# Spreading the queries of sixteen heads: four row groups of TensorE side by side, copied bank by bank

## The chip, the cores and the metric

The kernel runs on all 8 cores of one Trainium2 chip. Cores 0 to 3 are one die and work on batch element 0, cores 4 to 7 on batch element 1; the four cores of an element do the same work with the columns of the model width turned round, and each writes its own 32 of the 128 output columns. No core waits for another. The metric is the device time in microseconds of the slowest core; smaller is better.

## The reference, cut to what matters

The whole program is two blocks of attention, attention and feed-forward layers on x (2 x 128 x 128) with a context of 2048 rows. The change lies in the fourth layer, a cross attention with 16 heads of 8 columns (D = 128, 128 queries, 2048 keys):

```python
q = _split_heads(query @ wq_k + wq_b, H)          # query = layernorm(x), H = 16, dh = 8
k = _split_heads(key_in @ wk_k + wk_b, H)
v = _split_heads(value @ wv_k + wv_b, H)
logits = jnp.einsum('bhqd,bhkd->bhqk', q, k) / jnp.sqrt(jnp.asarray(dh, q.dtype))
logits = logits + neg[:, None, :, :]
attn = jax.nn.softmax(logits, axis=-1)
attn = attn * group_prob[:, None, :, :]
out = jnp.einsum('bhqk,bhkd->bhqd', attn, v)
```

## The kernel before, in words

Every engine has its own instruction list, written out by hand in its order; semaphores with constants tie them together. PSUM is one tensor `ps` of 8 banks of 512 f32 columns.

**Keys.** Each f32 key and query value is carried as a sum of three bf16 parts, so that the scores can be bf16 matmuls. `keys` holds, for each head, 56 rows in partitions 0 to 55 (the first 1024 keys) and 64 to 119 (the other 1024): 8 plus 48 rows of key parts, in the order that makes the products of parts. They reach it by a trip through memory (`save_keys`, `load_keys`).

**Queries.** The projection (L1020) leaves the queries of all heads with their 128 columns in the partitions: head i in partitions 8i to 8i + 7. VectorE adds the bias, scales them (L710) and splits them into the three parts `q_split` (L711 to L716). `spread_queries` (L1022 to L1032) brings each head's 8 rows to the 56 rows of both halves, repeated as `keys` needs them: three accumulating matmuls a head, one for each part, in which `spread[rows, r, j, :]` (32 partitions x 128, ones and zeros, laid out by POOL from `select` at L336 to L344) is the stationary operand and `q_split[rows, r, :]` (32 x 128) the moving one. With i = 4g + j, head i lies in row group g (partitions 32g to 32g + 31) at place j. Four heads that follow each other are therefore in the same row group. They are spread in five groups, QUERY_GROUPS, each into one bank of QUERY_BANKS (3 to 7), and ScalarE copies each bank's columns in one instruction to `queries` (bf16; L441 to L445): head 0, heads 1 to 3, then three times four heads. The last group's copy stands behind the first exponential.

**Scores.** `scores(i)` (L1034 to L1051) multiplies `queries` and `keys` of head i: 2 halves x 2 tiles of 64 rows, 512 columns each, into banks 0 to 3. VectorE adds the mask and finds the row minimum in one instruction of 2048 columns (`mask_scores`, L737), ScalarE takes the exponential of the 2048 columns (`exponentials`, L449), TensorE turns them in four quarters of four 128 x 128 transposes (`transpose_quarter`, L1068), into banks 4, 5 and 7 by turns. VectorE multiplies two quarters by the group probabilities straight from PSUM (`by_group`, L747), ScalarE copies two out (L458) for POOL to multiply (L363). `weigh_values` (L1087) sums over the keys, with four column groups of 32 side by side, and `gather_heads` turns the result back.

TensorE's order from L1099 on is: matmuls on ones (`keep_busy`, each matmul of two f32 records), `spread_queries(0)`, `(1)`, `scores(0)`, `spread_queries(2)`, `(3)`, `(4)`, `scores(1)`, `keep_busy("first exponentials", 6)`, and then for each head i: three quarters of i, `scores(i + 2)`, the fourth quarter, and half of a `weigh_values`. Scores of head i wait for the mask instruction of head i - 1, since both use banks 0 to 3.

**Ahead of it.** In the second layer TensorE computes `v0_psum` (L991), which ScalarE copies (L428), and then L994; VectorE forms x[2] (L666) and normalises it (L550 to L556), with POOL's power (L325) in between; TensorE transposes xn (L895), VectorE copies it (L560), and TensorE projects router and first layer (L1000, L1001). Beside that chain TensorE projects the values of the 16-head attention by quarters (`project_values`, L981) and ScalarE copies them (`copy_values`, L401). `third` is the packed tensor with `wq1` and `wq1_b`; `wob` a 128 x 128 buffer that is last read by L933.

Inputs are loaded by SP's queue at the start, in the order start, ctx_t, mask0, first, ctx_r, second, slots, third, mask1, g_t.

Of the kernel before, what the change touches and what calls it, by code (L numbers as in the profile page):

```python
# [12 lines left out]
ALU = mybir.AluOpType  # L13
ACT = mybir.ActivationFunctionType
# [6 lines left out]
B, N, D, T = 2, 128, 128, 2048  # L21
# [4 lines left out]
HEADS, DH = 16, 8  # L26
PARTS = 3
# [18 lines left out]
QUERY_GROUPS = ((0,), (1, 2, 3), (4, 5, 6, 7), (8, 9, 10, 11), (12, 13, 14, 15))  # L46
QUERY_BANKS = (3, 4, 5, 6, 7)

BUSY = {"loads": 8, "context": 6, "gates": 2, "queries' rows": 5, "query parts": 3, "first exponentials": 2,  # L50
# [39 lines left out]
q1_psum q_parts qr_psum queries_ready  # L90
# [28 lines left out]
def build(nc, a, out, k_dram):  # L119
    with ExitStack() as ctx:  # L120
# [11 lines left out]
        ident = w["ident"]  # L132
# [73 lines left out]
        mn = cols[:, 72:78]  # L206
        d_max, d_sum = cols[:, 40:48], cols[:, 56:64]
# [168 lines left out]
        def _(act):  # L376
# [51 lines left out]
            act.activation(t0[:, :], ps[:, 7, 0:N], ACT.Copy).then_inc(s["v0_ready"], 1)  # L428
            copy_values(2)
            act.wait_ge(s["logits_max"], 1)  # L430
# [10 lines left out]
            def copy_queries(n):  # L441
                first, last = QUERY_GROUPS[n][0], QUERY_GROUPS[n][-1]
                act.wait_ge(s["qr_psum"], n + 1)
                act.activation(queries[:, first:last + 1, :].rearrange("p h n -> p (h n)"),  # L444
                               ps[:, QUERY_BANKS[n], first % 4 * N:(last % 4 + 1) * N], ACT.Copy).then_inc(s["queries_ready"], 1)  # L445

# [20 lines left out]
            for n in range(4):  # L467
                copy_queries(n)
            exponentials(0)
            copy_queries(4)  # L470
# [63 lines left out]
        def _(dve):  # L534
# [134 lines left out]
            normalise(x[2], 2, lambda: third_part(1, 1))  # L669
            embedding_statistics(0, 1)  # L670
# [39 lines left out]
            link(dve.tensor_scalar(t0[:, :], ps[:, 5, 0:N], w["wq1_b"], -S1_SCALE, ALU.add, ALU.mult))  # L710
# [178 lines left out]
        def _(pe):  # L889
# [101 lines left out]
            mm(ps[:, 7, 0:N], xt, write_read[:, :], start=True, stop=True).then_inc(s["v0_psum"], 1)  # L991
            pe.wait_ge(s["v0_ready"], 1)
            pe.wait_ge(s["sm_ready"], 1)
            mm(ps[:, 6, 0:N], t1[:, :], t0[:, :], start=True, stop=True).then_inc(s["ro_psum"], 1)  # L994
            project_values(2)
# [23 lines left out]
            pe.wait_ge(s["third_in"], 16)  # L1019
            mm(ps[:, 5, 0:N], w["wq1"], xt, start=True, stop=True).then_inc(s["q1_psum"], 1)  # L1020

            def spread_queries(n):  # L1022

                for i in QUERY_GROUPS[n]:
                    g, j = i // 4, i % 4
                    rows = slice(32 * g, 32 * g + 32)
                    for r in range(PARTS):
                        if i == 0:
                            pe.wait_ge(s["q_parts"], r + 1)
                        ins = mm(ps[:, QUERY_BANKS[n], j * N:(j + 1) * N], spread[rows, r, j, :], q_split[rows, r, :],  # L1030
                                 start=(r == 0), stop=(r == PARTS - 1))
                ins.then_inc(s["qr_psum"], 1)  # L1032

            def scores(i):  # L1034
# [6 lines left out]
                for n, heads in enumerate(QUERY_GROUPS):  # L1041
                    if i == heads[0]:
                        pe.wait_ge(s["queries_ready"], n + 1)
# [9 lines left out]
            def transpose_quarter(i, q):  # L1053
# [6 lines left out]
                elif not before:  # L1060
                    pe.wait_ge(s["queries_ready"], {4: 2, 5: 3, 7: 5}[bank])
# [42 lines left out]
            for n in range(2, 5):  # L1104
                spread_queries(n)
            scores(1)
            pe.wait_ge(s["queries_ready"], 4)
            keep_busy("first exponentials", 6)
# [231 lines left out]
```

## Time and profile before

| what | us |
|---|---|
| median of 3 runs (lowest, highest) | 154.61 (154.29, 155.29) |
| the profiled execution, its own time | 154.91 |
| span of its slowest core, 7 | 153.0 |
| spans of the other cores | 150.3 to 151.8 |
| busy in the span: TensorE / VectorE / ScalarE / GpSimd | 138.0 / 110.5 / 90.0 / 55.8 |

The span runs from the first to the last instruction of a core, and the views give times from its start. PE is TensorE's matmuls, PEld its weight loads, DVE VectorE, ACT ScalarE, POOL GpSimd, SP the engine whose queue issues the DMAs.
### The profile page before, as it was taken

To read this page: it belongs to the slowest core of one execution; us is meant where nothing else is said; L and a number is where in the kernel's file an instruction comes from. 1 tells how busy PE (TensorE), PEld (TensorE's weight loads), DVE (VectorE), ACT (ScalarE), POOL (GpSimd) and SP (SyncE) were. 2 spreads that over 40 slices of the span, in tenths; PEclk is the share of its full clock that TensorE was granted. 3 is DMA by queue.
4 is the path that set the end of the run, shared out by engine and by line. 5 is a ranking of instruction groups with operands and counts; after the bars stand their busy time and mean duration, and the time that the engine had idled before them with its cause. 6 is when DMAs were issued, how large, how long until landed. Compare 5 with 4: busy or idle time off the path is not lost.

```text
span 153.0 us, 2912 instructions; the slowest of 8 cores (150.3 to 153.0 us)
## 1 busy us (share of the span) xinstructions
PE 138.0 (90%) x1098; PEld 95.7 (63%) x1098; DVE 110.5 (72%) x249; ACT 90.0 (59%) x148; POOL 55.8 (36%) x65
## 2 busy tenths in 40 slices
PE   7799998668968999799999999999998868999993
PEld 7693588465854775466666656666857656464552
DVE  0515687776467588999999999999555446989852
ACT  3805496924612776999898989898810312954440
POOL 4105000220013936576666667676793110000000
PEclk9999999955697559999999999999999999999999
DMA  5999999936388888999400000000995000000000
GB/s 138 244 281 335 298 327 352 360 94 178 95 160 174 146 173 208 375 318 312 163 0 4 0 0 6 0 2 4 214 219 120 0 0 0 0 0 4 0 2 9
DMA packets 5438, 20.32 MB, mean 133 GB/s; under 512 B 944, under 2 KB 1072, under 8 KB 4400
## 3 DMA queue, kind: packets, MB, share of 16 engines
q1 hardware_dynamic: 5424, 20.13, 46.9%
q8 instruction: 9, 0.15, 0.4%
q14 instruction: 5, 0.04, 0.1%
HBM read 18.54 MB, written 1.59 MB: 132 GB/s over the span
## 4 chain that ended last, share of the span: by engine, by line
PE 75%; DVE 8%; issue 8%; ACT 3%; DMA 2%; POOL 2%; POOLq 0%; DVEq 0%
PE ps L1068 20%; PE ps L1087 10%; PE ps L1049 6%; PE ps L1183 4%; PE ps L900 3%; PE ps L921 3%; PE ps L1030 3%; PE ps L955 2%; PE ps L981 2%; PE ps L926 2%; DMA start<-in_start 2%; PE ps L1192 2%; POOL rstd L325 2%; PE ps L1203 2%; PE ps L1160 1%
## 5 line engine op out<-in xcount | busy, mean ns | idle before, releaser
L363 POOL TENSOR_TENSOR weighted<-pc,g_t 128x512 f32<-128x512 f32 x30 | 37.8, 1283 | 20.1 <-ACT pc L458 20.1
L737 DVE CUSTOM_DVE_ANT_0 lg<-ps,mask 128x2048 f32<-128x2048 f32 x16 | 36.6, 2290 | 4.8 <-PE ps L1049 4.3
L1068 PEld LDWEIGHTS ps<-start,lg 128*128 128x128 f32 x256 | 28.7, 145 | 13.1 <-issue 7.5
L1068 PE MATMUL ps<-start,lg 128*128 128x128 f32 x256 | 35.9, 287 | 0.9 <-ACT lg L449 0.9
L449 ACT ACTIVATE lg<-lg,cols 128x2048 f32<-128x2048 f32 x16 | 32.1, 2004 | 7.8 <-DVE cols L737 7.7
L747 DVE TENSOR_TENSOR weighted<-ps,g_t 128x512 f32<-128x512 f32 x34 | 21.8, 683 | 1.7 <-PE ps L1068 1.7
L325 POOL TENSOR_TENSOR rstd<-ve,minus_half 128x1 f32<-128x1 f32 x6 | 4.1, 679 | 37.3 <-DVE ve L552 37.3
L900 PE MATMUL ps<-ones 128*128 128x128 f32 x90 | 16.5, 339 | 1.0 <-POOL ones L328 1.0
L1087 PE MATMUL ps<-weighted,v 128*32 128x256 f32 x256 | 16.7, 384 | 0.0
L458 ACT ACTIVATE pc<-ps 128x512 f32<-128x512 f32 x30 | 16.1, 583 | 0.5 <-PE ps L1068 0.5
L900 PEld LDWEIGHTS ps<-ones 128*128 128x128 f32 x90 | 15.0, 249 | 1.8 <-POOL ones L328 1.0
L1049 PE MATMUL ps<-keys_space,queries 56*128 56x512 bf16 x64 | 11.0, 426 | 0.4 <-DVE cols L737 0.4
L1087 PEld LDWEIGHTS ps<-weighted,v 128*32 128x32 f32 x256 | 6.9, 109 | 5.4 <-issue 2.0
L444 ACT ACTIVATE queries<-ps 128x512 bf16<-128x512 f32 (+2 forms) x5 | 2.5, 510 | 7.4 <-PE ps L1030 7.4
L895 PE MATMUL ps<-start,xn 128*128 128x128 f32 x6 | 2.3, 378 | 4.7 <-DVE xn L556 4.7
L519 ACT ACTIVATE weighted<-ps 128x256 f32<-128x256 f32 x8 | 3.1, 384 | 5.6 <-PE ps L1192 5.6
L981 PEld LDWEIGHTS ps<-second,context 128*128 128x128 f32 x32 | 5.6, 263 | 1.0 <-issue 1.0
L981 PE MATMUL ps<-second,context 128*128 128x128 f32 x32 | 5.8, 348 | 0.0
L409 ACT ACTIVATE lg<-lg,cols 128x512 f32<-128x512 f32 x4 | 3.2, 804 | 3.6 <-DVE cols L600 3.6
L1183 PE MATMUL ps<-context,lg 128*64 128x256 f32 x32 | 5.1, 395 | 0.0
L497 ACT ACTIVATE lg<-ps,cols 128x128 f32<-128x128 f32 x4 | 1.4, 366 | 6.3 <-DVE cols L812 6.3
L921 PE MATMUL ps<-context,t 128*128 128x512 f32 x8 | 5.0, 779 | 0.0
(238 smaller groups left out, 212.2 us busy)
## 6 DMA issues: line engine op xcount, KB each, us to landing
keys_space<-k_dram SPq DMA_DIRECT2D x24, 128.0 KB
early<-in_wu SPq DMA_DIRECT2D x1, 2048.0 KB, 9.4
context<-in_wg SPq DMA_DIRECT2D x1, 2048.0 KB, 16.8
keys_space<-in_bgu SPq DMA_DIRECT2D x2, 1024.0 KB, 10.7
k_dram<-saved SPq DMA_DIRECT2D x6, 256.0 KB, 5.5
context<-in_ctx_t SPq DMA_DIRECT2D x1, 1024.0 KB, 7.1
early<-in_mask SPq DMA_DIRECT2D x1, 1024.0 KB, 10.2
context<-in_ctx_r SPq DMA_DIRECT2D x1, 1024.0 KB, 14.1
```

The source lines that it names most:

```text
L363: pool.tensor_tensor(weights[i // 2 % 2][:, 4 * q:4 * q + 4, i % 2, :], pc[:, n % COPIES, :].rearrange("p (c n) -> p c n", c=4), g_t[:, 4 ...
L449: act.activation(ring[i % 3], ring[i % 3], ACT.Exp, bias=mn[:, i % 3:i % 3 + 1], scale=-1.0, accum_out=den1[:, i:i + 1]).then_inc(s["exp_r ...
L458: act.activation(pc[:, n % COPIES, :], ps[:, BANK[i, q], :], ACT.Copy).then_inc(s["pt_copied"], 1)
L737: dve.tensor_tensor_reduce(ring[i % 3], ps[:, 0:4, :].rearrange("p a n -> p (a n)"), mask1[:, :], 1.0, FAR, ALU.add, ALU.min, mn[:, i % 3: ...
L747: dve.tensor_tensor(weights[i // 2 % 2][:, 4 * q:4 * q + 4, i % 2, :], ps[:, BANK[i, q], :].rearrange("p (c n) -> p c n", c=4), g_t[:, 4 * ...
L900: mm(ps[:, bank, 0:128], ones[:, :], ones[:, :], start=True, stop=True)
L921: mm(ps[:, q, :], t0[:, :], ctx_t[:, q * 512:(q + 1) * 512], start=True, stop=True).then_inc(s["s0_psum"], 1)
L981: ins = mm(ps[:, q, n * 128:(n + 1) * 128], ctx_t[:, t:t + 128], w["wv1"], start=True, stop=True)
L1049: ins = mm(ps[:, 2 * tile + half, :], queries[rows, i, :], keys[rows, i, half * 512:(half + 1) * 512], start=True, stop=True)
L1068: ins = tp(ps[:, bank, n * 128:(n + 1) * 128], ring[i % 3][:, c * 128:(c + 1) * 128], ident)
L1087: ins = mm(ps[32 * j:32 * j + 32, VALUE_BANKS[g], 0:256], v[:, c, 32 * (i // 4):32 * (i // 4) + 32], weights[g % 2][:, c, :, :].rearrange( ...
L1183: ins = mm(ps[64 * j:64 * j + 64, bank + p % 2, 0:F1], slots_t[:, 2 * p + j, :], weight[:, 2 * p + j, :], start=True, stop=True)
```

## The change

The query weights are reordered on the chip: a permuted identity (`turn(ident)`) turns the bias in a matmul with one column, and a permuted copy of `wq1` (`turn(w["wq1"])`) takes its place in the projection. Head i now lies in row group i % 4 at place i // 4, so that heads 4j to 4j + 3 are one in each row group. They go to banks 4 to 7, head i to bank 4 + i % 4. Heads 4 to 15 are spread as one group of 36 matmuls, with the row group as the innermost loop, and wait for the copy of heads 1 to 3, whose banks they share. ScalarE copies head 0, heads 1 to 3 (128 columns from each of three banks), and then one bank after another (three heads, 384 columns, each), all ahead of the first exponential. TensorE waits for the first of these four copies and does three matmuls on ones ahead of the second scores ("second scores"); the two behind them go to bank 4 and no longer wait for a copy. `bias_turned` is one column of `cols`, `turned` is the buffer `wob`. The wait for `third` moves from the projection to ahead of L994, and ScalarE has one too.

```diff
+QUERY_GROUPS = ((0,), (1, 2, 3), tuple(range(4, HEADS)))
+QUERY_BANK = 4
+QUERY_TURN = {i: 1 if i == 0 else 2 if i < 4 else 3 + i % 4 for i in range(HEADS)}
-BUSY = {... "query parts": 3, "first exponentials": 2,
+BUSY = {... "query parts": 3, "second scores": 3, "first exponentials": 2,
...
             act.activation(t0[:, :], ps[:, 7, 0:N], ACT.Copy).then_inc(s["v0_ready"], 1)
+            def turn(columns):
+                act.activation(turned.rearrange("p (g j d) -> p g j d", g=4, j=4), columns.rearrange("p (j g d) -> p g j d", j=4, g=4),
+                               ACT.Copy).then_inc(s["turned_ready"], 1)
+            act.wait_ge(s["third_in"], 16)
+            turn(ident)
             copy_values(2)
+            act.wait_ge(s["turned_psum"], 1)
+            turn(w["wq1"])
             act.wait_ge(s["logits_max"], 1)
...
-            for n in range(4):
-                copy_queries(n)
+            act.wait_ge(s["qr_psum"], 1)
+            copy_queries(slice(0, 1), slice(QUERY_BANK, QUERY_BANK + 1), slice(0, N))
+            act.wait_ge(s["qr_psum"], 2)
+            copy_queries(slice(1, 4), slice(QUERY_BANK + 1, QUERY_BANK + 4), slice(0, N))
+            act.wait_ge(s["qr_psum"], 3)
+            for g in range(4):
+                copy_queries(slice(4 + g, HEADS, 4), slice(QUERY_BANK + g, QUERY_BANK + g + 1), slice(N, 4 * N))
             exponentials(0)
-            copy_queries(4)
...
             normalise(x[2], 2, lambda: third_part(1, 1))
+            dve.wait_ge(s["turned_psum"], 1)
+            step(dve.tensor_copy(bias_turned, ps[:, 5, 0:1]))
             embedding_statistics(0, 1)
...
-            link(dve.tensor_scalar(t0[:, :], ps[:, 5, 0:N], w["wq1_b"], -S1_SCALE, ALU.add, ALU.mult))
+            link(dve.tensor_scalar(t0[:, :], ps[:, 5, 0:N], bias_turned, -S1_SCALE, ALU.add, ALU.mult))
...
+            pe.wait_ge(s["third_in"], 16)
             pe.wait_ge(s["v0_ready"], 1)
             pe.wait_ge(s["sm_ready"], 1)
             mm(ps[:, 6, 0:N], t1[:, :], t0[:, :], start=True, stop=True).then_inc(s["ro_psum"], 1)
+            pe.wait_ge(s["turned_ready"], 1)
+            mm(ps[:, 5, 0:1], turned, w["wq1_b"], start=True, stop=True).then_inc(s["turned_psum"], 1)
             project_values(2)
...
-            pe.wait_ge(s["third_in"], 16)
-            mm(ps[:, 5, 0:N], w["wq1"], xt, start=True, stop=True).then_inc(s["q1_psum"], 1)
+            pe.wait_ge(s["turned_ready"], 2)
+            mm(ps[:, 5, 0:N], turned, xt, start=True, stop=True).then_inc(s["q1_psum"], 1)
             def spread_queries(n):
-                for i in QUERY_GROUPS[n]:
-                    g, j = i // 4, i % 4
-                    rows = slice(32 * g, 32 * g + 32)
+                if n == 2:
+                    pe.wait_ge(s["queries_ready"], 2)
+                for j in sorted({i // 4 for i in QUERY_GROUPS[n]}):
                     for r in range(PARTS):
-                        if i == 0:
+                        if n == 0:
                             pe.wait_ge(s["q_parts"], r + 1)
-                        ins = mm(ps[:, QUERY_BANKS[n], j * N:(j + 1) * N], spread[rows, r, j, :], q_split[rows, r, :],
-                                 start=(r == 0), stop=(r == PARTS - 1))
+                        for g in range(4):
+                            if 4 * j + g in QUERY_GROUPS[n]:
+                                rows = slice(32 * g, 32 * g + 32)
+                                ins = mm(ps[:, QUERY_BANK + g, j * N:(j + 1) * N], spread[rows, r, j, :], q_split[rows, r, :],
+                                         start=(r == 0), stop=(r == PARTS - 1))
                 ins.then_inc(s["qr_psum"], 1)
...
             scores(0)
-            for n in range(2, 5):
-                spread_queries(n)
+            spread_queries(2)
+            pe.wait_ge(s["queries_ready"], QUERY_TURN[4])
+            keep_busy("second scores", 4)
             scores(1)
-            pe.wait_ge(s["queries_ready"], 4)
-            keep_busy("first exponentials", 6)
+            keep_busy("first exponentials", 4)
```

The other lines of the change adapt the waits of `scores`, `transpose_quarter` and `weigh_values` to the new counts of `queries_ready`.

## Rows read from the trace of the kernel before

**Rows 1.** The cores: span and mean granted clock of TensorE

```profile
core 7: 153.0 us, clock 0.933
```

**Rows 2.** The page's row of the granted clock, 40 equal slices

```profile
PEclk9999999955697559999999999999999999999999
```

**Rows 3.** The chain of waits of core 7: start us, us, what

```profile
49.13 3.05 PE ps L1030 x34
52.19 0.97 PE ps L1049 x4
53.16 1.15 PE ps L900 x4
54.30 2.56 PE ps L1068 x12
56.87 0.98 PE ps L1049 x4
...
66.11 1.46 PE ps L1068 x12
67.57 0.54 PE ps L1049 x4
```

**Rows 4.** Timeline of ScalarE, core 7, 48 to 54 us: start, length, instruction

```profile
48.20 0.49 ACT L444 ACTIVATE queries<-ps 128x384 bf16<-128x384 f32 x1 [0.34 <-PE ps L1030]
...
51.39 0.60 ACT L444 ACTIVATE queries<-ps 128x512 bf16<-128x512 f32 x1 [0.24 <-PE ps L1030]
51.88 1.99 ACT L449 ACTIVATE lg<-lg,cols 128x2048 f32<-128x2048 f32 x1
53.78 0.19 ACT L449 ACTIVATION_READ_ACCUMULATOR lg<-lg,cols 128x1 f32 x1
```

**Rows 5.** Timeline of VectorE, core 7, 49 to 62 us

```profile
49.28 2.29 DVE L737 CUSTOM_DVE_ANT_0 lg<-ps,mask 128x2048 f32<-128x2048 f32 x1 [0.81 <-PE ps L1049]
...
53.20 2.29 DVE L737 CUSTOM_DVE_ANT_0 lg<-ps,mask 128x2048 f32<-128x2048 f32 x1 [1.61 <-PE ps L1049]
...
55.49 1.32 DVE L747 TENSOR_TENSOR weighted<-ps,g_t 128x512 f32<-128x512 f32 x2
57.87 2.29 DVE L737 CUSTOM_DVE_ANT_0 lg<-ps,mask 128x2048 f32<-128x2048 f32 x1 [1.06 <-PE ps L1049]
...
61.29 2.28 DVE L737 CUSTOM_DVE_ANT_0 lg<-ps,mask 128x2048 f32<-128x2048 f32 x1
```

**Rows 6.** Timeline of TensorE's matmuls, core 7, 48 to 52 us

```profile
48.10 1.04 PE L1049 MATMUL ps<-keys_space,queries 56*128 56x512 bf16 x4
49.06 3.12 PE L1030 MATMUL ps<-q_split,spread 32*128 32x128 bf16 x36
```

**Rows 7.** The page's groups: count, busy us, mean ns of one, idle before

```profile
L1087 PE MATMUL ps<-weighted,v 128*32 128x256 f32 x256 | 16.7, 384 | 0.0
```

**Rows 8.** Stretches of core 7: length, busy by engine (instructions), clock, DMA

```profile
45.70:47.70 2.00, 1.48 (x15) 1.04 (x15) 1.79 (x9) 0.12 (x1) 0.00 (x0) 1.00 0.82 165
47.80:49.80 2.00, 2.00 (x17) 0.97 (x15) 1.16 (x10) 0.55 (x2) 1.38 (x1) 0.50 0.93 182
...
55.90:57.90 2.00, 2.00 (x10) 0.83 (x9) 0.94 (x3) 2.00 (x3) 0.00 (x0) 0.50 0.80 168
58.10:60.10 2.00, 1.77 (x16) 1.48 (x14) 2.00 (x3) 0.61 (x2) 1.85 (x2) 1.00 0.86 190
```

The engines in these rows are PE, PEld, DVE, ACT and POOL, in this order.

**Rows 9.** The same of core 0, around its first stretch of low clock

```profile
30.50:32.50 2.00, 0.33 (x3) 0.14 (x3) 1.49 (x6) 0.60 (x1) 0.93 (x1) 1.00 0.26 97
32.70:34.70 2.00, 1.61 (x4) 0.93 (x4) 1.13 (x7) 0.11 (x1) 0.00 (x0) 0.50 0.34 75
...
37.30:39.30 2.00, 1.95 (x10) 1.55 (x9) 0.73 (x6) 1.06 (x3) 0.00 (x0) 0.50 0.06 21
39.50:41.50 2.00, 2.00 (x18) 1.92 (x18) 1.04 (x5) 1.21 (x2) 0.00 (x0) 1.00 0.75 203
```

**Rows 10.** The load of `third`, L256: issue, and time to landing

```profile
L256 SPq DMA_DIRECT2D third<-in_third x1: 442/442/442, 4.7 to 4.7; - x1
...
DMA to landing us min/median/max: 18.8/18.8/18.8
```

**Rows 11.** Timeline of core 7, 33 to 35 us

```profile
33.48 0.60 ACT L401 ACTIVATE v<-ps 128x512 f32<-128x512 f32 x1 [2.59 <-PE ps L981]
...
34.16 0.48 DVE L643 BATCH_NORM_STATS2 se_stats<-se 128x6 f32<-128x128 f32 x2
...
34.30 0.47 PE L895 MATMUL ps<-start,xn 128*128 128x128 f32 x1 [0.86 <-DVE xn L556]
...
34.81 0.29 DVE L560 COPY xnt<-ps 128x128 f32<-128x128 f32 x1 [0.17 <-PE ps L895]
```

More of the change, by code:

```diff
@@ L44 @@
 KEY_GROUPS = ((0, 1, 2, 3), (4, 5, 6, 7), (8, 9, 10, 11), (12, 13, 14, 15))
-QUERY_GROUPS = ((0,), (1, 2, 3), (4, 5, 6, 7), (8, 9, 10, 11), (12, 13, 14, 15))
-QUERY_BANKS = (3, 4, 5, 6, 7)
-BUSY = {"loads": 8, "context": 6, "gates": 2, "queries' rows": 5, "query parts": 3, "first exponentials": 2,
+QUERY_GROUPS = ((0,), (1, 2, 3), tuple(range(4, HEADS)))
+QUERY_BANK = 4
+QUERY_TURN = {i: 1 if i == 0 else 2 if i < 4 else 3 + i % 4 for i in range(HEADS)}
+QUERY_COPIES = 6
+BUSY = {"loads": 8, "context": 6, "gates": 2, "queries' rows": 5, "query parts": 3, "second scores": 3, "first exponentials": 2,
         "soft mixture's rows": 5, "normalised heads": 2, "output's rows": 2, "self attention's rows": 4,
@@ L89 @@
 h0_psum rl_psum logits_max router_exp gelu0_ready hw_ready ht_psum ht_first ht_ready f0_psum
-q1_psum q_parts qr_psum queries_ready
+q1_psum turned_psum turned_ready q_parts qr_psum queries_ready
 scores_psum scores_masked exp_ready pt_psum pt_copied pg_dve pg_pool pv_psum heads_copied heads_psum heads_summed
@@ L206, in build @@
         mn = cols[:, 72:78]
+        bias_turned, turned = cols[:, 91:92], wob[:, :]
         d_max, d_sum = cols[:, 40:48], cols[:, 56:64]
@@ L440, in _, with copy_queries @@
             act.activation(scratch[0], alpha, ACT.Exp)
[L441 to L445, printed above, removed]
+            def copy_queries(heads, banks, columns):
+                act.activation(queries[:, heads, :], ps[:, banks, columns].rearrange("p a (h n) -> p (a h) n", n=N), ACT.Copy)\
+                   .then_inc(s["queries_ready"], 1)
             def exponentials(i):
@@ L1040, in scores @@
                         pe.wait_ge(s[f"keys_in{n}"], 16 * 2 * (PARTS + 1))
-                for n, heads in enumerate(QUERY_GROUPS):
-                    if i == heads[0]:
-                        pe.wait_ge(s["queries_ready"], n + 1)
+                if i < 8:
+                    pe.wait_ge(s["queries_ready"], QUERY_TURN[i])
                 if i:
@@ L1060, in transpose_quarter @@
                 elif not before:
-                    pe.wait_ge(s["queries_ready"], {4: 2, 5: 3, 7: 5}[bank])
+                    pe.wait_ge(s["queries_ready"], QUERY_TURN[bank])
                 elif before[-1] in VIA_COPY:
@@ L1075, in weigh_values @@
                     pe.wait_ge(s["v_ready"], 2)
-                    pe.wait_ge(s["queries_ready"], 4)
+                    pe.wait_ge(s["queries_ready"], QUERY_TURN[6])
                 if half == 0 and g and VALUE_BANKS[g] == 6:
@@ L1103, in _ @@
             scores(0)
-            for n in range(2, 5):
-                spread_queries(n)
+            spread_queries(2)
+            pe.wait_ge(s["queries_ready"], QUERY_TURN[4])
+            keep_busy("second scores", 4)
             scores(1)
-            pe.wait_ge(s["queries_ready"], 4)
-            keep_busy("first exponentials", 6)
+            keep_busy("first exponentials", 4)
             for i in range(HEADS):
```

## Prediction

> **What bounds the kernel now.** I read the views in this order: the cores, the granted clock, the chain of waits, ScalarE's and VectorE's instructions, and then two stretches by clock. Core 7 is the slowest with 153.0 us [rows 1], so times below are its own, unless another core is named. The row of the granted clock has two low places, one around 31 to 41 us and one that begins near 48 and ends near 58 [rows 2]; the change lies in front of and inside the second. There the chain of waits is TensorE's almost without a break [rows 3]: 34 of the spreading matmuls (L1030) hold it for 3.05 us, then come the second head's scores (0.97), four matmuls on ones (1.15, two keep_busy matmuls of two records each), the first head's twelve transposes (2.56) and the third head's scores (0.98). At 57.87 VectorE's masking of head 2 takes the chain over. From there VectorE works without a pause: masks begin at 57.87 and 61.29, each 2.3 us long with 1.3 of L747 between them [rows 5]. So whatever moves the start of that mask at 57.87 moves all that follows, and I follow the change to that one instant.
>
> ScalarE stands close behind: its last copy before the first exponential begins at 51.39, and the exponential runs from 51.88 to 53.87 [rows 4]. Its sum is read out until 53.97, so the transposes could not begin before that; TensorE, through with its matmuls on ones, begins them at 54.1. Both are late at the same time, so neither alone gives anything.
>
> **The change part by part.** *Spreading heads 4 to 15.* The 36 matmuls take from 49.06 to 52.19 [rows 6]. An f32 transpose of 128 columns costs 0.213 at this clock (2.56 / 12 [rows 3]); half of that for bf16, 0.107, agrees with the scores, where two times 512 columns in a row take 0.97, or 0.12 for 128. One behind another the 36 would be 3.84 us. They take 3.1, which I put down to the places where the row group changes and the new group starts beside the old. After the change each four neighbours are in four row groups and four banks. Bounds: 9 steps of 0.107 with one matmul's 0.3 us of run-out, 1.25 us; or the 3.84 of no overlap at all. The nearest row is that of L1087, four column groups beside each other: 256 matmuls of 384 ns each in 16.7 us, 65 ns apiece [rows 7], so nearly four at once. I take 1.25.
>
> The Trainium skill (TensorE: Matmul & The Clock Gate, Part 3) gives 3.07 times for four row tiles with 512 columns. As an estimate from that page the 36 would take 3.84 / 3.07 = 1.25 and the run-out besides, 0.3 us more than I take. No row here shows four row groups at once.
>
> *Where this starts.* Heads 1 to 3 are spread side by side too, so the nine matmuls behind head 0 are out of the way some 0.3 us sooner; but the first scores wait for ScalarE's copy of head 0 as well, and I give them 0.1 us. Spreading then runs from 48.96 to 50.2. Its new wait, on the copy of heads 1 to 3, is over at 48.7 or before [rows 4], ahead of it.
>
> *ScalarE.* Two copies of 512 columns and one behind the exponential become four of 384 ahead of it. One of 384 takes 0.49 [rows 4]; in a row the next begins 0.1 before the end of the last (51.39 + 0.60 against 51.88), so four take 4 x 0.39. From 50.25 the exponential can start at 51.8, where it started at 51.88. The faster spreading is used up here. The copy that stood behind the exponential (53.87) goes, and nobody waited for it.
>
> The Trainium skill (TensorEngine Tiling (Array Packing), PSUM Bottleneck) warns that after such a speedup the copies out of PSUM may become the bottleneck. The rows agree: of some 2 us won in spreading, 0.1 is left for the exponential.
>
> *TensorE behind the spreading.* It now waits for the first of the four copies (50.25 + 0.49, 50.75) and does three keep_busy matmuls, six records. Four cost 1.15, and one more record at this clock 0.213, so six cost 1.58 and the second scores begin at 52.35. They began at 52.1: 0.25 later, since the first mask has long ended (49.28 + 2.29 [rows 5]). Two keep_busy matmuls stand behind them as before, and the transposes begin at 54.35, also 0.25 late. Queued behind the added wait are just these; VectorE waits for the scores, begins mask 1 at 53.45 and ends it at 55.75 [rows 5].
>
> *The clock.* It is at 1.00 until 47.7 and 0.50 from 47.8 to 57.9, and 1.00 from 58.1: low for 10.2 us [rows 8]. Core 0 shows another length, low from between 32.5 and 32.7 to between 39.3 and 39.5, 6.8 us [rows 9]. Ahead of both rises TensorE did full-width f32 work almost without a pause (2.00 of 2.00 with ten matmuls; 1.95 of 2.00). In 47.80 to 49.80 it was 2.00 of 2.00 busy as well, but with matmuls over 32 and 56 rows, and no rise followed for eight us. After the change the 32-row matmuls are over at 50.2, and from 50.75 on come keep_busy, scores on both halves of the array, keep_busy and transposes without a pause over 0.2 us. Before, such work began at 52.1. I take it that the low stretch gets the other length seen, 6.8 us, and ends at 54.6. From both sides: 58.0 as before, or a rise as soon as about 51.2.
>
> With a rise at 54.6: of the twelve transposes 1.2 are done at the low clock, 10.8 cost 0.122 each (twelve take 1.46 at the full clock [rows 3]), until 55.95; the third scores take 0.54 instead of 0.98 [rows 3], until 56.55. VectorE, free at 55.75, needs 1.32 for L747 and begins mask 2 at 57.1. Before: 57.87. That is -0.75, and the bound is now VectorE's own queue, so more clock alone would give nothing.
>
> *The early edits.* "third" is issued at 4.7 and lands 18.8 later, at 23.5 [rows 10], so the moved wait at about 31 costs nothing. The first turn (one 128x128 copy, 0.27) and the bias matmul fall into TensorE's idle 0.86 ahead of L895 at 34.30 [rows 11]: they move project_values(2) by up to 0.5. ScalarE idles 2.59 ahead of its copy at 33.48; the first turn falls into that, the second behind the copy, where the chain does not pass through ScalarE. Without that cover these would cost 0.5 and 0.3. VectorE's copy of the bias column stands between L556 and the statistics L643 (34.16 + 0.48 = 34.64), and L560 begins at 34.81 [rows 11]: slack 0.17, and a 128x1 instruction is 0.15. Where a core's transpose is faster, up to 0.1 shows. I take 0.05, bounds 0 and 0.15. The product with the turned weights costs what it did.
>
> **Sum.** -0.75 + 0.05 = -0.7 us. The profiled execution took 154.91 (span 153.0 and 1.9 around it): 154.2. The median shown is 154.61, 0.3 lower, which makes the prediction 153.9.
>
> **Rivals.** The times are set against the median, as the prediction is.
> 1. *The clock comes back at 58.0 as before.* For it: no row shows the full-width stretch mixed with scores and short pauses at just this place leading to a rise. Then the transposes from 54.35 take 2.56, the scores 0.98, and mask 2 begins at 58.1: +0.25, with the bias copy +0.3, that is 154.9.
> 2. *The row groups don't run together.* The 36 matmuls take 3.84 and end at 52.9 to 53.1; only then do four copies and three keep_busy matmuls start, which formerly stood beside or behind other work. The second scores begin at 55.2 and mask 1 at 56.3; it ends at 58.6, L747 at 59.9, mask 2 begins there: +2.1, 156.7. Every us over the 1.25 makes both the exponential and the keep_busy matmuls late by itself, so past about 2.0 us the kernel is slower than before, even with a rise at 54.6. Against it: the overlap at changes of row group and L1087.
> 3. *The clock comes back at about 51.2.* The second scores begin at 51.7, mask 1 at 52.3, the transposes with the exponential's end at 53.95 and are through at 55.4, the third scores at 55.95: mask 2 at 56.1, -1.75, 152.9. Against it: 32-row matmuls and a wait fill most of the time ahead.
>
> **How the numbers follow.** Forecast 0.57, rival 1 0.23, rival 2 0.10, rival 3 0.10. Forecast and rival 1 hold 0.80; with 0.5 of doubt on either side of them in copies and run-outs, the range is 153.2 to 155.3. One per cent, 1.5 us, is about what a measurement of this kernel tells from no change. Faster by more: rival 3, and 0.05 of the forecast's own spread, 0.15. Slower by more: rival 2, 0.10. Within: 0.75.
>
> **What would show it.** The 36 matmuls of L1030's successor within 1.3 us; four ScalarE copies of 384 back to back and the exponential right behind; second scores 0.2 to 0.3 us later against the first scores; a low stretch of 6.8 us on most cores; mask 2 about 9.1 us behind the start of the first scores (57.1 against 48.0), where it is 9.8 now (57.87 against 48.1). It is wrong if the clock stays low for 10.2 us, if the spreading takes over 1.5 us, or if the first exponential begins more than 0.5 us behind the end of the first mask.

## The result and the profile after

Over 12 runs of each on one chip, in turn, the changed kernel took 155.72 us and the kernel before 155.02. The ratio is 1.0068 [1.0036, 1.0101]: about 0.7% slower. A second comparison of the same two kernels (below) gave 1.0047 [1.0020, 1.0074]. The prediction, 153.9 us with a range to 155.3, had the sign wrong. The profiled execution took 155.69 us. In some executions the cores of a die ran at a further lowered clock; these are left out of the ratios, so that the one of experiment 1 rests on five executions, those of 5, 6 and 7 on four each, that of the changed kernel in 8 on three and the first run of experiment 3 on two, and in the profiles of 1 and 6 one pair of cores is not read.

The cores of that execution, as [rows 1] for before. Before, all eight lay within 2.7 us; now the fastest and the slowest are 5.7 apart:

```profile
core: us from the first to the last instruction, mean granted TensorE clock
...
core 3: 147.8 us, clock 1.000
core 4: 152.2 us, clock 0.921
...
core 6: 153.5 us, clock 0.936
core 7: 148.5 us, clock 0.992
```

The row of the granted clock of core 6, the slowest, as [rows 2]. The second low place, around 48 to 55 us, is shorter. A third, at 124 to 131, is new:

```profile
PEclk9999989995697589999999999999999995999999
```

The chain of waits of core 6, as [rows 3] (start, length, what held it). Its first scores begin at 48.09, those of core 7 before at 48.10, so the two can be laid over each other without a shift:

```profile
49.13 1.11 PE ps L1055 x36
50.26 0.50 ACT queries L457
50.80 1.65 PE ps L919 x6
52.45 0.97 PE ps L1073 x4
...
55.84 1.20 DVE weighted L766 x2
57.04 2.12 DVE lg L756
...
126.28 3.68 PE ps L1184 x16
129.96 1.72 PE ps L1189 x4
131.68 0.44 PE ps L1194 x4
```

The change did around 50 us what it should. L1055, the successor of L1030, holds the chain for 1.11 us and not 3.05, and the mask takes the chain over at 57.04. The same place of the chain of the kernel before, core 7, late in the kernel (L1160 is L1184 after, L1165 is L1189, L1170 is L1194):

```profile
127.22 2.05 PE ps L1160 x16
129.27 1.72 PE ps L1165 x4
130.99 0.44 PE ps L1170 x4
```

At 126.28 the changed kernel is still 0.94 us ahead. Then the 16 matmuls of the experts' scores take 3.68 instead of 2.05, and at L1194 it is 0.69 behind. So the loss comes in 20 matmuls that the change does not touch, 75 us after it.

TensorE, ScalarE and VectorE of core 6 around the change (start, length, engine, line, operation, tiles, count, and in brackets the idle time ahead with what ended it), as [rows 4 to 6]:

```profile
49.06 1.15 PE L1055 MATMUL ps<-q_split,spread 32*128 32x128 bf16 x36
50.80 1.65 PE L919 MATMUL ps<-ones 128*128 128x128 f32 x6 [0.60 <-ACT queries L457]
52.39 1.04 PE L1073 MATMUL ps<-keys_space,queries 56*128 56x512 bf16 x4
...
54.37 1.66 PE L1092 MATMUL ps<-start,lg 128*128 128x128 f32 x12
```

```profile
50.26 1.64 ACT L457 ACTIVATE queries<-ps 128x384 bf16<-128x384 f32 x4 [1.93 <-PE ps L1055]
51.76 2.02 ACT L462 ACTIVATE lg<-lg,cols 128x2048 f32<-128x2048 f32 x1
```

```profile
53.46 2.29 DVE L756 CUSTOM_DVE_ANT_0 lg<-ps,mask 128x2048 f32<-128x2048 f32 x1 [1.89 <-PE ps L1073]
...
56.96 2.28 DVE L756 CUSTOM_DVE_ANT_0 lg<-ps,mask 128x2048 f32<-128x2048 f32 x1
```

The spreading is 1.15 us long, the four copies follow at once and the exponential right behind them, at 51.76 (51.88 before). Mask 2 starts at 56.96, 8.87 behind the first scores; before it was 9.77.

Stretches of core 6, as [rows 8] (stretch, length, busy time and count of PE, PEld, DVE, ACT, POOL, granted clock, DMA share, GB/s). The low stretch that begins at 47.9 has ended between 54.6 and 54.8. TensorE is idle for most of 124.30 to 126.30, and from 126.4 on the clock is 0.50, the lower level of 1.2 GHz, until it is 1.00 (2.4 GHz) again by 129.9:

```profile
48.00:50.00 2.00, 1.91 (x40) 1.04 (x40) 1.25 (x8) 0.33 (x1) 1.48 (x1) 0.50 0.93 202
52.60:54.60 2.00, 2.00 (x10) 1.25 (x7) 1.14 (x1) 1.28 (x2) 2.00 (x1) 0.50 0.78 173
54.80:56.80 2.00, 2.00 (x18) 1.41 (x17) 2.00 (x5) 1.00 (x1) 0.01 (x1) 1.00 0.79 171
124.30:126.30 2.00, 0.35 (x3) 0.16 (x2) 0.91 (x4) 0.00 (x0) 0.55 (x1) 1.00 0.00 0
126.50:128.50 2.00, 2.00 (x11) 2.00 (x11) 0.46 (x2) 0.00 (x0) 0.00 (x0) 0.50 0.00 0
129.90:131.90 2.00, 2.00 (x9) 0.97 (x7) 1.87 (x3) 1.08 (x5) 0.00 (x0) 1.00 0.00 0
```

The same two places of the kernel before, core 7, 0.9 us later in the span. TensorE was just as idle and the clock stayed at 1.00:

```profile
125.20:127.20 2.00, 0.38 (x2) 0.14 (x1) 0.91 (x4) 0.00 (x0) 0.55 (x1) 1.00 0.00 0
127.30:129.30 2.00, 2.00 (x17) 2.00 (x18) 1.05 (x3) 0.16 (x1) 0.00 (x0) 1.00 0.00 0
```

This late fall is on cores 0, 1, 2 and 6 of the changed kernel (152.7, 151.2, 153.3, 153.5 us) and on no core of before. Core 4 has none, but its low stretch near 47 is still 10.2 us, and its mask 2 comes 9.57 behind the first scores. Core 5 has the low stretch of 6.8 us near 47 and no late fall, with the same idle time ahead of the same matmuls:

```profile
125.39 2.05 PE L1184 MATMUL ps<-t,se_t 128*128 128x128 f32 x16 [0.51 <-DVE t L825]
```

```profile
125.40:127.40 2.00, 2.00 (x17) 2.00 (x18) 1.11 (x3) 0.09 (x1) 0.00 (x0) 1.00 0.00 0
```

Cores 3 and 7 show a surprise of the other sign: near 47 their clock does not fall at all, mask 2 comes 7.87 behind the first scores, and they are through at 147.8 and 148.5. Not all of that comes from this place: the low stretch that the other cores have between 30 and 41 us is missing too, and their first scores begin at 45.08 and 45.84. Of the 5.7 us between core 3 and core 6, 3.0 are there before the first scores, 1.0 comes up to mask 2, and 1.6 is the late fall. A launch lasts as long as its slowest core, so none of that is seen in the time.

### The profile page after: what moved, and what is told of

Same layout as the page of the kernel before. It is cut to its first block, busy times and chain, and to the rows that moved or that the text cites. A ratio compares the mean times of both kernels' runs of the same rounds, so it can differ in the third digit from the quotient of the medians.

```text
span 153.5 us, 2937 instructions; the slowest of 8 cores (147.8 to 153.5 us)
## 1 busy us (share of the span) xinstructions
PE 136.6 (89%) x1106; PEld 94.6 (62%) x1106; DVE 110.4 (72%) x250; ACT 90.0 (59%) x151; POOL 55.8 (36%) x65
## 4 chain that ended last, share of the span: by engine, by line
PE 66%; DVE 10%; issue 9%; DMA 7%; ACT 4%; POOL 1%; SPq 1%; POOLq 0%; DVEq 0%
PE ps L1092 19%; PE ps L1111 10%; DMA early<-in_mask 7%; PE ps L1073 6%; PE ps L1207 4%; PE ps L974 3%; PE ps L919 3%; PE ps L1184 2%; PE ps L1000 2%; PE ps L1216 2%; PE ps L1227 2%; DVE lg L756 1%; POOL rstd L330 1%; PE ps L1258 1%; PE ps L1023 1%
## 5 line engine op out<-in xcount | busy, mean ns | idle before, releaser
L1092 PE MATMUL ps<-start,lg 128*128 128x128 f32 x256 | 35.0, 281 | 1.5 <-ACT lg L462 1.5
L1092 PEld LDWEIGHTS ps<-start,lg 128*128 128x128 f32 x256 | 27.7, 142 | 13.6 <-issue 6.7
L919 PE MATMUL ps<-ones 128*128 128x128 f32 x96 | 18.1, 345 | 1.6 <-POOL ones L333 1.0
L919 PEld LDWEIGHTS ps<-ones 128*128 128x128 f32 x96 | 16.3, 254 | 2.7 <-POOL ones L333 1.0
L1073 PE MATMUL ps<-keys_space,queries 56*128 56x512 bf16 x64 | 10.5, 410 | 0.3 <-ACT queries L457 0.3
L914 PE MATMUL ps<-start,xn 128*128 128x128 f32 x6 | 2.3, 378 | 4.8 <-DVE xn L573 4.8
L457 ACT ACTIVATE queries<-ps 128x384 bf16<-128x384 f32 (+1 forms) x6 | 2.3, 457 | 6.9 <-PE ps L1055 6.9
L392 ACT ACTIVATE early<-early,cols 128x512 f32<-128x512 int32 x3 | 1.9, 712 | 6.0 <-DMA early<-in_mask 6.0
L1000 PEld LDWEIGHTS ps<-second,context 128*128 128x128 f32 x32 | 4.8, 228 | 1.0 <-issue 1.0
L1000 PE MATMUL ps<-second,context 128*128 128x128 f32 x32 | 5.0, 314 | 0.0
L974 PEld LDWEIGHTS ps<-weighted,context 128*128 128x128 f32 x32 | 4.5, 217 | 0.6 <-issue 0.6
```

The source lines that it names most:

```text
L919: mm(ps[:, bank, 0:128], ones[:, :], ones[:, :], start=True, stop=True)
L974: ins = mm(ps[:, 6, 0:N], ctx_r[:, c, :], p0_t[:, c * 128:(c + 1) * 128], start=(c == 0), stop=(c == C - 1))
L1000: ins = mm(ps[:, q, n * 128:(n + 1) * 128], ctx_t[:, t:t + 128], w["wv1"], start=True, stop=True)
L1073: ins = mm(ps[:, 2 * tile + half, :], queries[rows, i, :], keys[rows, i, half * 512:(half + 1) * 512], start=True, stop=True)
L1092: ins = tp(ps[:, bank, n * 128:(n + 1) * 128], ring[i % 3][:, c * 128:(c + 1) * 128], ident)
```

## The experiments

My theory (A): around 50 us the change gives its 0.9 us, and because all later work lies earlier against the places where the clock can fall, the idle 1.1 us ahead of L914 at 125.44 now makes the clock fall on some cores, which costs 1.6 us there. Rivals: (B) the change costs time by itself in another place; (C) how much work TensorE does around the idle time decides about the late fall, whatever its place in time. Each ratio below is against the kernel before on the same chip. `BUSY` holds how many keep_busy matmuls (on ones, results unused) each place does; its changes alter no result.

**1. Fill TensorE's idle time ahead of the late fall.** In the changed kernel:

```diff
-        "soft mixture's rows": 5,
+        "soft mixture's rows": 9,
```

> The changed kernel with four more matmuls on ones (9 instead of 5) at 'soft mixture's rows', in a gap of 1.14 us in which TensorE waits for the normalised rows of the sixth layer norm. Theory A: the change saves about 0.9 us around the first heads, as forecast, and loses it because the clock falls once more at about 126 us, for 3.4 us, on the cores where it had come back early. Then this kernel shows no low clock between 115 and 140 us, the 20 matmuls of the expert scores take 3.6 us instead of 5.2 on core 6, and the kernel stands at 0.990 to 0.997 of the kernel before. Rival B: the change costs by itself (turning, bias, copies), and the late fall is an accident of the one profiled execution: then the ratio stays at 1.005 to 1.01.

Measured: 0.9934 [0.9898, 0.9970]. On none of the six cores read is the clock low between 115 and 140 us. Core 1, TensorE:

```profile
122.31 2.17 PE L919 MATMUL ps<-ones 128*128 128x128 f32 x18
124.73 0.33 PE L914 MATMUL ps<-start,xn 128*128 128x128 f32 x1 [0.25 <-DVE xn L573]
125.56 2.05 PE L1184 MATMUL ps<-t,se_t 128*128 128x128 f32 x16 [0.50 <-DVE t L825]
```

The idle time ahead of L914 is 0.25 instead of 1.14, L1184 takes 2.05 as before the change, and the kernel is 1.1 to 1.3% faster than the changed one (by its 1.0047 and its 1.0068).

**2. The same fill in the kernel before**, as a control: is the fill a gain of its own?

```diff
-        "soft mixture's rows": 5,
+        "soft mixture's rows": 9,
```

> The kernel before with the four matmuls on ones of e1 at 'soft mixture's rows' (9 instead of 5). It shows no low clock there, so by theory A they do nothing: ratio 0.998 to 1.002, and the gain of e1 over the kernel before (0.6%) is the change's own, set free. By rival D, that these matmuls are a gain of their own that has nothing to do with the change: ratio 0.990 to 0.995.

Measured: 1.0015 [0.9998, 1.0032]. Nothing to gain there, since there was no fall. So of experiment 1 against this control, 0.9934 / 1.0015 = 0.992, some 1.2 us of 155 are the change's own gain. The two intervals leave some 0.6 us on either side of that, and the 0.9 us read in the trace lie within. Rival B falls: no cost of the edits that would turn the gain into a loss is hidden elsewhere.

**3. Delay the late part, with the fill as it is.** Four more keep_busy matmuls where the chain passes through them, some 0.7 us, put the late work back to where it lay before:

```diff
-        "output's rows": 2,
+        "output's rows": 6,
```

> The changed kernel with four more matmuls on ones at 'output's rows' (6 instead of 2), on the chain, so that everything behind about 116 us is 0.9 us later and comes to lie where it lay in the kernel before. Theory A (the second fall of the clock hangs on where the waits of TensorE between 121 and 126 us come to lie, earlier by 0.9 us): no second fall on most cores, and although 0.9 us of work is put on the chain the time is lower than the changed kernel's, ratio to the kernel before 0.997 to 1.003. Rival B: a plain 0.9 us more, ratio 1.011 to 1.015. Rival C, that the fall hangs on the amount of work there and not on its place: the fall stays, ratio 1.011 to 1.015 as well.

Measured: two times, 154.38 and 155.15 us, no interval. The late fall was on two of eight cores. Too little to lean on, so it was run again, unchanged:

> e5 once more, for an interval: the changed kernel with four matmuls on ones put on the chain at 'output's rows' (6 instead of 2), 0.7 to 0.9 us. Theory A (place of the waits against the clock): ratio 0.999 to 1.005, no higher than the changed kernel's 1.0047 to 1.0068, though the work is on the chain. Rival C (amount): 1.009 to 1.013.

Measured: 1.0017 [0.9981, 1.0052], and the late fall on one core of eight. Stretches of core 3 of this kernel, and the matmul with the idle time ahead of it:

```profile
124.30:126.30 2.00, 0.40 (x2) 0.14 (x1) 0.91 (x4) 0.00 (x0) 0.55 (x1) 1.00 0.00 0
126.50:128.50 2.00, 2.00 (x17) 1.92 (x18) 1.05 (x3) 0.24 (x1) 0.00 (x0) 1.00 0.00 0
```

```profile
125.51 0.33 PE L914 MATMUL ps<-start,xn 128*128 128x128 f32 x1 [1.14 <-DVE xn L573]
```

The idle time is the same 1.14 us, and the clock stays up. Work that is 0.7 us longer on the chain (from the attention's transpose at 114.68 to L914 at 125.51 10.83 us; 10.13 on core 6 without it, 115.31 to 125.44) does not lengthen the total: it takes 0.7 us and there are fewer falls at 1.6 each. That speaks for the place in time and against rival C. But the interval overlaps that of the changed kernel, so "faster" is not shown.

The profiles say more than the ratios. On each core, take the start of L1184 (L1160 in the kernel before) and count it from the fall of the clock near 47 us:

| cores | L1184 begins behind the fall near 47 us | late falls |
|---|---|---|
| before, 8 cores | 79.0 to 80.0 | none |
| changed (its own profile and experiment 4), 7 cores, low stretch 6.8 us | 77.7 to 78.4 | all 7, each 78.5 behind |
| changed, 4 cores, low stretch 6.8 us | 78.5 to 79.0 | none |
| changed, 3 cores, low stretch 10.2 us | 80.3 to 80.4 | none |
| with the delay, both runs, 13 cores, low stretch 6.8 us | 78.5 to 79.6 | none |
| with the delay, 2 cores, low stretch 10.2 us | 81.1 to 81.2 | both, each 81.9 behind |

Left out are three cores whose clock did not fall near 47: two of the changed kernel without a late fall, one with the delay that has one. The idle times ahead of L1184 are the same in all rows, 1.14 and 0.5 us. So the late fall comes at a fixed distance from the earlier one, and it comes only where L1184 has begun before that place, 0.1 to 0.8 us before it, so that both idle times are just over. The late falls of experiments 5 and 6 keep to it as well: 78.5 or 81.9 us behind the fall near 47, and 0.6 to 1.3 behind the start of L1184. The change moved L1184 from 79.0 and more to 78.4 and less on seven cores, and the delay moved it back. That shows the place in time as what the change altered, and takes rival C out as the reason for this loss. The idle time is needed besides: in the kernel of experiment 1 four of the six cores read begin L1184 at 78.1 to 78.4, and with the fill none of them falls. What fixes such a place on a core is not shown.

**4. The changed kernel once more**, beside the others on that chip, with no edit:

> The changed kernel itself, beside the kernel before and the variants on one chip. Theory A: 1.004 to 1.010 again, and the second fall of the clock near 125 us on those cores where the low stretch before 55 us was 6.8 us long and ahead of it the clock fell near 47 us; cores where it doesn't fall near 125 us lie 1.5 us or so lower from the start of the sixth norm to the end.

Measured: 1.0047 [1.0020, 1.0074]; late fall on cores 0, 1 and 3. The loss repeats, and so does its cause, in part on other cores. The expectation missed in one point: cores 2, 4 and 5 had the low stretch of 6.8 us too and no late fall, as the table of experiment 3 has it. The profiled execution is the fastest of the nine, 153.92 us, though it has three late falls: its slowest core has one and is through at 151.8, because its first scores began at 46.55 and not at 48.09.

**5. Undo the side-by-side order** within the new arrangement: the same matmuls, banks, copies and waits, with the row group as the outermost loop:

```diff
-                for j in sorted({i // 4 for i in QUERY_GROUPS[n]}):
-                    for r in range(PARTS):
...
-                        for g in range(4):
+                for g in range(4):
+                    for j in sorted({i // 4 for i in QUERY_GROUPS[n]}):
+                        for r in range(PARTS):
```

> The changed kernel with the loops of spread_queries turned round: row group outermost, so that nine matmuls of one row group follow each other, as before the change; banks, copies and keep_busy stay. If running beside each other is what shortens the spreading, the 36 matmuls take 3.1 us again instead of 1.1, the first exponential begins about 2 us later, mask 2 1.5 to 2.5 us later against the first scores (10.4 to 11.4 us), and the ratio is 1.01 to 1.02 if the late fall stays or 1.00 to 1.01 if it goes. If the order made no difference the time would be the changed kernel's, 1.007.

Measured: 1.0124 [1.0089, 1.0160]. Core 0, TensorE:

```profile
47.52 2.68 PE L1055 MATMUL ps<-q_split,spread 32*128 32x128 bf16 x36
```

The 36 matmuls take 2.68 instead of 1.15 us (3.1 was expected), six cores keep a low stretch of 10.2 us, and mask 2 lies 11.0 behind the first scores on core 0 (9.77 before). Three cores have the late fall besides. The speed of the spreading therefore comes from the order, and it is needed for the early return of the clock. Without it the arrangement is slower than the kernel before, as rival 2 had it from some 2.0 us of spreading on.

**6. Take away the keep_busy matmuls that the change adds**:

```diff
-    "second scores": 3,
+    "second scores": 0,
```

> The changed kernel without its three keep_busy matmuls ahead of the second scores (0 instead of 3). If the early return of the clock (low for 6.8 us instead of 10.2) rests on them, TensorE now idles about 0.8 us ahead of the second scores, which begin 0.8 us earlier (with the end of the first mask), the low stretch is 10.2 us again on most cores, mask 2 begins 9.5 to 9.8 us behind the first scores instead of 8.87, and the late fall goes too: ratio 0.998 to 1.004. If the return rests on the faster spreading alone, the low stretch stays 6.8 us and mask 2 begins 8.1 to 8.6 us behind the first scores.

Measured: 0.9998 [0.9963, 1.0032]. Core 7, TensorE, then its stretches:

```profile
49.48 1.03 PE L1073 MATMUL ps<-keys_space,queries 56*128 56x512 bf16 x4 [1.51 <-DVE cols L756]
```

```profile
53.80:55.80 2.00, 2.00 (x10) 0.84 (x9) 0.93 (x2) 1.66 (x3) 0.20 (x1) 0.50 0.72 169
56.00:58.00 2.00, 1.68 (x17) 1.41 (x17) 2.00 (x3) 0.76 (x2) 1.89 (x2) 1.00 1.05 214
```

TensorE idles for 1.51 us ahead of the second scores and the clock, low since 45.7, comes back only at 55.9 (TensorE's clock is 0.50 in the first stretch and 1.00 in the second). On four of the six cores read the low stretch is 10.2 us, and mask 2 comes 9.67 behind the first scores. The keep_busy matmuls buy the early return. Yet the time is no worse than with them (against 1.0068 even lower, the intervals lie apart; against 1.0047 they overlap): less is gained at 55, and of the six cores only core 3 has the late fall.

**7. Fill early as well, ahead of the transpose at 44 us**, in the hope that the clock would then not fall near 47, as on cores 3 and 7 of the changed kernel:

```diff
-    "queries' rows": 5,
-    "soft mixture's rows": 5,
+    "queries' rows": 9,
+    "soft mixture's rows": 9,
```

> The changed kernel with four more matmuls on ones at 'soft mixture's rows' (9) and four more at 'queries' rows' (9 instead of 5), into the 1.07 us in which TensorE waits for the normalised rows ahead of the query projection. In the profile of the changed kernel the two cores on which the clock didn't fall near 47 us need 7.9 us from the first scores to mask 2 instead of 8.87, and 2.8 us less in all. If the fall near 47 us hangs on TensorE's idle time ahead of it, as the one near 125 us does, it goes on most cores: mask 2 at 7.8 to 8.3 us behind the first scores, ratio 0.975 to 0.988. If not, it stands where e1 does, 0.993.

Measured: 0.9937 [0.9917, 0.9956], no different from experiment 1. Core 7, stretches:

```profile
45.20:47.20 2.00, 1.48 (x19) 0.89 (x17) 1.73 (x8) 0.06 (x1) 0.00 (x0) 1.00 0.85 165
47.40:49.40 2.00, 1.83 (x40) 1.03 (x40) 1.26 (x9) 0.40 (x2) 1.41 (x1) 0.50 0.89 190
```

The expectation missed: on five of eight cores the low stretch of 6.8 us stays. The idle time right ahead of the fall stays: TensorE is busy for 1.48 of 2.00 us in 45.20 to 47.20, where the changed kernel's core 6 has 1.44 in 45.80 to 47.80. The same two fills in the kernel before:

> The kernel before with the same eight matmuls (9 and 9). The change shortens the spreading and changes when the clock comes back; with a full clock throughout, the spreading before takes 36 x 0.056, some 1.7 us with overlaps instead of 0.6, and lies beside the first mask of 2.3 us. Theory A: with the clock held up the change has little left to win, and this kernel lies within 0.5% of e7 (0.975 to 0.990). If the faster spreading is worth something by itself, e7 is lower by 0.5 us or more.

Measured: 1.0016 [0.9995, 1.0038], as the control of experiment 2. This expectation missed with the other: the clock was not held up, so the two kernels lie 0.8% apart and not within 0.5%.

**8. Fill right ahead of the fall near 47**, between the product of the queries and their parts, with the late fill kept:

```diff
-    "query parts": 3,
-    "soft mixture's rows": 5,
+    "query parts": 6,
+    "soft mixture's rows": 9,
```

> The changed kernel with four more matmuls on ones at 'soft mixture's rows' (9), as in e1, and three more at 'query parts' (6 instead of 3), into the 0.6 us in which TensorE waits for the split queries just ahead of the fall of the clock near 47 us; four more at 'queries' rows' (e7) ended at 44.4 us and left that fall on five of eight cores. [...] Then the clock stays at 1.00 there on most cores, mask 2 begins 7.9 us behind the first scores, the slowest core wins 1 to 3 us over e1, ratio 0.975 to 0.988. If the fall can't be moved from there, 0.993 as e1 and e7.

Measured: 0.9871 [0.9832, 0.9910], the best of all. Three of its cores, and core 7's TensorE:

```profile
core 1: 147.9 us, clock 1.000
...
core 4: 147.1 us, clock 1.000
...
core 7: 150.4 us, clock 0.965
```

```profile
45.23 1.50 PE L919 MATMUL ps<-ones 128*128 128x128 f32 x12
...
48.24 0.68 PE L1055 MATMUL ps<-q_split,spread 32*128 32x128 bf16 x36
...
50.90 0.61 PE L1073 MATMUL ps<-keys_space,queries 56*128 56x512 bf16 x4 [0.45 <-DVE cols L756]
```

On no core does the clock fall near 47. The 36 matmuls now take 0.68 us, the second scores wait for VectorE, and mask 2 comes 7.86 us behind the first scores. The kernel of experiment 1 differs by this one fill: 0.9934 [0.9898, 0.9970], whose interval just touches this one. Experiment 7, 0.9937, lies apart, but differs in the early fill as well. In the traces mask 2 comes 1.0 us sooner behind the first scores than in experiment 1 (7.86 against 8.86), which is 0.65% of 155 us, the size of the difference. That cores 1 and 4 are through so early has a second reason, as with cores 3 and 7 above: they have no low stretch between 30 and 41 us either. The same two edits in the kernel before:

> The kernel before with the same seven matmuls (9 and 6). If the clock stays at 1.00 on most cores, second scores come 3.2 us behind the first and mask 2 7.9 us for the changed order; here, where the spreading of heads 4 to 15 has 36 x 0.056 us under the first mask, mask 2 comes 8.0 to 8.9 us behind the first scores. Theory A: ratio 0.980 to 0.993, and 0.2 to 1.0 us behind e9. If the fall stays, 1.000 to 1.003.

Measured: 0.9907 [0.9880, 0.9934]. Core 7, TensorE and a stretch:

```profile
48.00 1.77 PE L1030 MATMUL ps<-q_split,spread 32*128 32x128 bf16 x36
50.66 1.01 PE L1049 MATMUL ps<-keys_space,queries 56*128 56x512 bf16 x4 [0.89 <-DVE cols L737]
```

```profile
50.80:52.80 2.00, 2.00 (x9) 1.03 (x6) 1.08 (x1) 2.00 (x3) 2.00 (x2) 0.50 0.78 148
```

Most of the gain is thus to be had without the change. Since the late fill alone gave the kernel before nothing (1.0015), it is the fill at "query parts" that gives it. At the full clock the old order still has 0.89 us of idle time behind its spreading, so the 1.1 us that it takes longer (1.77 against 0.68) are not on the path. But nothing is done in that gap, and the clock, which was expected to stay at 1.00 on most cores, falls at 48 to 51 on all of them, for 3.4 us on seven. The difference between the two, 0.4%, is not separated by the intervals.

**9. Which part of experiment 8 keeps the clock up?** Experiment 8 without the matmuls of "second scores":

```diff
-    "second scores": 3,
+    "second scores": 0,
```

> e9 without the three keep_busy matmuls ahead of the second scores (0 instead of 3). If the clock stays high through the spreading these have no work left to do, since the second scores wait for the first mask: the same as e9 within 0.3%. If the clock falls near 47 us after all on some cores, they are needed for its early return, and this kernel lies 0.5% or more behind e9, near 1.000.

Measured: 0.9931 [0.9901, 0.9962]. Neither branch of the expectation came about: the clock stays up through the spreading, which takes 0.68 us, and falls behind it, for 3.4 us around 49 to 51 on all cores. Core 0, stretches:

```profile
49.30:51.30 2.00, 0.09 (x8) 0.00 (x0) 1.93 (x2) 1.68 (x5) 2.00 (x2) 1.00 0.87 186
51.50:53.50 2.00, 2.00 (x9) 1.02 (x7) 1.05 (x1) 1.85 (x2) 2.00 (x2) 0.50 0.70 177
```

The matmuls of "second scores" are needed. At the full clock the faster spreading leaves TensorE idle for 2 us; without work in that gap it gives back in clock what it saved. The falls are read on all eight cores; that they cost the 0.6% is argued from them, as the intervals of this and of experiment 8 still overlap.

## Why the prediction was wrong

By its own steps, core 6 after against core 7 before:

- Spreading: 1.25 predicted, 1.15 measured. The trace has 3.84 / 1.15 = 3.3 times, the last matmul's run-out included. The Trainium skill (TensorE: Matmul & The Clock Gate, Part 3) gives 3.07 times for four row groups, by which the estimate was 0.3 us more than mine; here the measurement decides for the shorter time.
- First exponential: 51.8 predicted, 51.76 measured. It came 0.1 us earlier against the first scores, though the spreading saved 2 us. The rest went into the four copies in a row, 50.26 to 51.90. By that the rule of the Trainium skill (TensorEngine Tiling (Array Packing), PSUM Bottleneck) that the copies can become the bottleneck agrees with the trace.
- Second scores: 52.35 predicted, 52.39 measured. First transposes: 54.35, measured 54.37.
- Clock: a low stretch of 6.8 us that ends at 54.6 was predicted; 6.8 and 54.7 on core 6, and 6.8 on five of the eight cores. Rivals 1 and 3 are out for these; core 4 went by rival 1, and cores 3 and 7 had no fall at all, which I had not considered.
- Mask 2: 57.1 predicted, 56.96 measured; 9.1 behind the first scores, measured 8.87. The gain by then is 0.9 us and not 0.75.
- Early edits: 0.05 predicted. From the transpose L914 at 33.57 to the queries' product on core 0 it is 10.91 us and was 10.90; the pair of transposes ahead of it is 0.02 further apart. So 0.02 to 0.03 us.
- Rival 2 is out: the row groups run together, as L1087 had suggested [rows 7].

The step that failed is "So whatever moves the start of that mask at 57.87 moves all that follows, and I follow the change to that one instant." The mask did move, and 69 us of work moved with it, to 126.28. But there the time of 20 matmuls depends on where they lie: 5.23 us from L1184 to L1194 instead of 3.61. That is +1.6 on four of eight cores against the -0.9 won, and the slowest core is one of the four: +0.7 on the chain, +0.5 in the span, +0.7 in the median. So the term that was put at nothing without a reason is the clock behind the mask: +1.6 us. Neither the forecast nor a rival held a second fall of the clock. The trace of before could have warned: a stretch of two us with TensorE busy for 0.38 us, right in front of f32 matmuls on the chain.

The 1.8 us between the forecast, 153.9, and the median, 155.72, are made up so: +1.6 of the late fall, -0.2 of a gain that was larger than forecast, and +0.4 of the starting point, as the forecast was counted down from the median of three runs before (154.61), and twelve gave 155.02. Counted from 155.02, the forecast is 154.3 and still has the wrong sign. The range of the prediction, 153.2 to 155.3, is not quite the sum that it names, which gives 153.4 to 155.4; the result lies outside both.

Shown by runs: the late fall is the loss (experiment 1 removes it and the time goes to 0.9934, with nothing gained in the control); the gain ahead of it is real; the fall goes away by filling the idle time; and with the idle time unfilled, whether a core has it goes by where L1184 lies against a fixed distance from the fall near 47, as the table of experiment 3 has for 37 cores without an exception. So cores with the same idle time and nearly the same start of L1184 (126.28 on core 6 after, 126.34 on core 3 in the second run of experiment 3) went different ways: one is 78.4 behind its fall near 47, the other 79.0. Open is what fixes these places on a core. The 1.6 us are not dealt to the same cores in two executions, so the size of the loss is one of chance: 0.7% and 0.5% in two measurements.

## What to carry to other kernels

A gain in the middle of a kernel moves everything behind it. Go through the later rows of the granted clock and look for pauses of TensorE followed by work on the chain: a pause at which the clock has just held is a price that any shift can call in, and a few unused matmuls in it are the insurance (1.0015 in the control, from 1.0068 to 0.9934 in the changed kernel). When a clock stretch is on the path, first try fills in the idle time right ahead of it; here fills alone gave the old kernel 0.9907, where the reordering of weights, copies and banks gave 1.0068 by itself and 0.9934 with the late fill. And on eight cores read all of them: a kernel whose cores end between 147.8 and 153.5 us has its slowest core's trouble as its time.

## What was not expected of the hardware

- At the lower clock the 36 matmuls over 32 rows took 3.12 us in the order of before [rows 6], 2.68 with each row group's matmuls in a row (experiment 5) and 1.15 side by side; at the full clock 1.77 before and 0.68 after. So the order of issue is worth a factor of 2.7 at the one and 2.6 at the other.
- A TensorE that is 1.91 of 2.00 us busy with such matmuls (48.00 to 50.00 on core 6) did not bring the clock back, while work from 50.80 on that was mostly full-width f32 was followed by its return at 54.7. The same was seen ahead of the change [rows 8, 9]. That it is the kind of matmul which counts is not isolated: behind the 32-row matmuls TensorE also idled for 0.60 us, and in experiments 8 and 9 low stretches that began behind the spreading ended after 3.4 us.
- One idle stretch with 0.35 of 2.00 us busy was followed by a fall to 0.50 and another with 0.38 or 0.40 was not, in the same kernel section. What told them apart was the distance from an earlier fall of the clock on the same core: the late falls came 78.5 or 81.9 us behind it, and only where the idle stretch had ended 0.1 to 1.3 us before that.
